# Where the next tile's rows and the next expert's weights are prepared within a step of a routed expert network

## The diff under test

For each of the three compute engines, the work on tile n's rows moves from the middle of the work on tile n-1 to the start of step n. The two gate/up units of the arriving expert are prepared right after it, ahead of the SiLU and hf of tile n-1; before, ScalarE did one in the middle and one at the end of the step, and VectorE did one at the end of the step and the other in the middle of the next. The down weights move from behind the four SiLU (or hf) to behind the first two. The operations, their shapes and their number are the same.

```diff
 # ScalarE, in step(i, c)
-                    if has(i, c, 0) and not has(i, c, 1):
-                        rows_high(i, c)
+                    if has(i, c, 0):
+                        t, h, u = at(i, c)
+                        act.wait_ge(k_T, t + 1)
+                        wait(act, k_GU, FQ * (t - 1))
+                        act.activation(xH[:, u], bT[u][:, 0:DC * TS].rearrange("p (c s) -> p c s", c=DC), ACT.Copy,
+                                       scale=XS).then_inc(a_x, 1)
+                    if arriving(i, c):
+                        high(act, 2 * (UN * i + c + 1))
+                        high(act, 2 * (UN * i + c + 1) + 1)
...
-                            if f == FB - 1:
-                                if has(i, c, 0):
-                                    rows_high(i, c)
-                                if arriving(i, c):
-                                    high(act, 2 * (UN * i + c + 1))
-                        if arriving(i, c):
-                            down_high(act, UN * i + c + 1)
+                            if f == FB - 1 and arriving(i, c):
+                                down_high(act, UN * i + c + 1)
                         act.wait_ge(v_h, FC * (t + 1))
                         wait(act, k_D, t - 1)
                         act.activation(hH[:, u], hf[:], ACT.Copy).then_inc(a_h, 1)
...
-                    if arriving(i, c):
-                        high(act, 2 * (UN * i + c + 1) + 1)
 # TensorE, in step(i, c)
-                    if has(i, c, 0) and not has(i, c, 1):
-                        turn(i, c)
+                    if has(i, c, 0):
...
+                        mm.then_inc(k_T, 1)
...
                             mm.then_inc(k_GU, 1)
-                            if q == 0 and has(i, c, 0):
-                                turn(i, c)
 # VectorE, in step(i, c)
-                    if has(i, c, 0) and not has(i, c, 1):
-                        rows_low(i, c)
+                    if has(i, c, 0):
...
+                    if arriving(i, c):
+                        low(dve, 2 * (UN * i + c + 1))
+                        low(dve, 2 * (UN * i + c + 1) + 1)
...
-                            if f == FB - 1:
-                                if has(i, c, 0):
-                                    rows_low(i, c)
-                                if arrived(i, c):
-                                    low(dve, 2 * (UN * i + c) + 1)
-                        if arriving(i, c):
-                            down_low(dve, UN * i + c + 1)
+                            if f == FB - 1 and arriving(i, c):
+                                down_low(dve, UN * i + c + 1)
                         dve.wait_ge(a_h, t + 1)
                         dve.tensor_tensor(hL[:, u], hf[:], f32(hH[:, u]), ALU.subtract).then_inc(v_l, 1)
...
-                    if arriving(i, c):
-                        low(dve, 2 * (UN * i + c + 1))
```

More of the change, by code:

```diff
@@ L1142, in arriving @@
             return isinstance(i, int) and UN * i + c + 1 < E
-        def arrived(i, c):
-            return isinstance(i, int) and 0 < UN * i + c < E
         def wait(eng, s, value):
@@ L1260, in _ @@
                 down_high(act, 0)
[L1262 to L1267, removed]
                 def step(i, c):
@@ L1337, in _ @@
                 kept = {}
[L1339 to L1348, removed]
                 def step(i, c):
@@ L1353, in step @@
                     e1, e2 = two_experts(pe, i, c, kept)
-                    if has(i, c, 0) and not has(i, c, 1):
-                        turn(i, c)
+                    if has(i, c, 0):
+                        t, h, u = at(i, c)
+                        x4, h4 = c % XR, i + c // XR
+                        pe.wait_ge(l_x[x4], 16 * TH * (h4 + 1))
+                        wait(pe, v_x, t - 1)
+                        for s in range(TH):
+                            for k in range(DC):
+                                mm = pe.transpose(bT[u][:, TS * k + 128 * s:TS * k + 128 * (s + 1)],
+                                                  xt[:, x4, s, 128 * k:128 * (k + 1)], ident[:])
+                        mm.then_inc(k_T, 1)
                     if has(i, c, 1):
@@ L1504, in _ @@
                 down_low(dve, 0)
[L1506 to L1518, removed]
                 kept = {}
@@ L1523, in step @@
                     e1, e2 = two_experts(dve, i, c, kept)
-                    if has(i, c, 0) and not has(i, c, 1):
-                        rows_low(i, c)
+                    if has(i, c, 0):
+                        t, h, u = at(i, c)
+                        x4, h4 = c % XR, i + c // XR
+                        dve.wait_ge(a_x, t + 1)
+                        dve.scalar_tensor_tensor(out=xL[:, u], in0=bT[u][:, 0:DC * TS].rearrange("p (c s) -> p c s", c=DC),
+                                                 scalar=XS, in1=xH[:, u], op0=ALU.mult, op1=ALU.subtract
+                                                 ).then_inc(v_x, 1)
+                        dve.wait_ge(l_x[x4], 16 * TH * (h4 + 1))
+                        wait(dve, a_y, TH * (t - UN + 1))
+                        dve.tensor_tensor(both_w[:, c % UN], xt[:, x4, :, DIM:ROWW],
+                                          which[:, bass.ds(TH * t, TH), :], ALU.mult).then_inc(v_b, 1)
+                        dve.wait_ge(v_b, t + 1)
+                        dve.tensor_reduce(wt[:, c % UN, :], both_w[:, c % UN], AX.X, ALU.add).then_inc(v_w, 1)
+                    if arriving(i, c):
+                        low(dve, 2 * (UN * i + c + 1))
+                        low(dve, 2 * (UN * i + c + 1) + 1)
                     if has(i, c, 1):
```

## The program it belongs to

```python
x = x + tanh(g_xattn[0]) * xattn(layernorm(x), ctx_768, ...)
xf = layernorm(x).reshape(n, 256)
probs = softmax(xf @ router_w.T)            # only the top 2 of 8 kept, renormalised
g = einsum("nd,edf->nef", xf, gate_w) + gate_b
u = einsum("nd,edf->nef", xf, up_w) + up_b
h = silu(g) * u
expert_out = einsum("nef,efd->ned", h, down_w) + down_b
y = einsum("ne,ned->nd", probs, expert_out)
return x + tanh(g_ffn[0]) * y
```

## Baseline

| what | value |
|---|---|
| median of three runs (lowest to highest) | 594.54 us (589.54 to 596.52) |
| the profiled execution: its time, its span | 594.54 us, 592.8 us |
| TensorE matmul busy (PE) | 489.4 us, 83% |
| TensorE weight load busy (PEld) | 438.6 us, 74% |
| VectorE busy (DVE) | 427.1 us, 72% |
| ScalarE busy (ACT) | 340.4 us, 57% |
| GpSimd busy (POOL) | 290.5 us, 49% |
| share of L1369, the gate and up matmuls, in the chain that ended last | 18% |

### Its profile

The page is one execution under the profiler, slowest core; times in us unless marked ns, Lnnn a source line. Parts: engine busy times, 40 slices in busy tenths (PEclk is TensorE's granted clock), DMA queues, the critical chain, the costliest instruction groups (busy, mean ns, idle before and its releaser), DMA issues. The chain is left out here.

```text
span 592.8 us, 15127 instructions
## 1 busy us (share of the span) xinstructions
PE 489.4 (83%) x4723; PEld 438.6 (74%) x4724; DVE 427.1 (72%) x902; ACT 340.4 (57%) x638; POOL 290.5 (49%) x252
## 2 busy tenths in 40 slices
PE   4874989999999999999989841689899999999920
PEld 3763888887888888888877631479889999999920
DVE  5963689999889999989998658487876554545410
ACT  4731556677576667666665673477775545455510
POOL 9403555456635456545456420605556766555440
PEclk9986899999999999999995955589999999999985
DMA  8677456655466455635331267757743443343233
GB/s 205 180 193 148 98 109 171 169 163 125 113 167 163 107 153 122 184 93 147 87 81 33 71 214 238 243 168 201 188 84 67 74 71 51 57 69 53 30 43 124
DMA packets 69023, 74.88 MB, mean 126 GB/s; under 512 B 28745, under 2 KB 57249, under 8 KB 68785
## 3 DMA queue, kind: packets, MB, share of 16 engines
q1 hardware_dynamic: 60912, 63.23, 40.0%
q0 software_dynamic: 8064, 11.06, 11.5%
HBM read 42.51 MB, written 14.98 MB: 97 GB/s over the span
## 5 line engine op out<-in xcount | busy, mean ns | idle before, releaser
L358 POOL TENSOR_TENSOR PL<-PT 125x448 f16<-125x448 f32 x96 | 100.6, 1051 | 134.6 <-ACT PT L489 134.6
L489 ACT ACTIVATE PT<-bank 125x448 f32<-125x448 f32 x192 | 104.0, 544 | 90.5 <-PE bank L623 89.5
L781 DVE TENSOR_REDUCE mx<-bank 112x1 f32<-112x375 f32 x256 | 130.9, 542 | 32.4 <-PE bank L608 31.0
L1239 POOL DMA_INDIRECT acc_scr<-ys,slot_row x42 | 66.9, 1594 | 82.7 <-ACT ys L1304 73.7
L608 PE MATMUL bank<-KS,QS 97*112 97x376 f32 x256 | 91.5, 378 | 13.2 <-DVE mx L781 10.6
L623 PE MATMUL bank<-QS,KS 98*125 98x256 f32 x384 | 84.3, 305 | 7.6 <-DMA QS<-nm 6.5
L1531 DVE SCALAR_TENSOR_TENSOR hf<-bank,ub,sg 128x256 f32<-128x256 f32 x84 | 38.4, 482 | 50.8 <-ACT sg L1281 50.7
L623 PEld LDWEIGHTS bank<-QS,KS 98*125 98x125 f32 x384 | 67.1, 195 | 8.9 <-DMA QS<-nm 7.0
L1369 PE MATMUL bank<-xH,GH 128*128 128x256 f16 x336 | 66.0, 279 | 6.3 <-issue 2.4
L1369 PE MATMUL bank<-xH,GL 128*128 128x256 f16 x336 | 65.7, 278 | 0.0
L1369 PE MATMUL bank<-xL,GH 128*128 128x256 f16 x336 | 65.7, 278 | 0.0
(11 more groups left out here) (215 smaller groups left out, 1083.4 us busy)
## 6 DMA issues: line engine op xcount, KB each, us to landing
KS<-kH SPq DMA_DIRECT2D x128, 94.0 KB, 2.2
KS<-kL SPq DMA_DIRECT2D x64, 94.0 KB, 2.2
QS<-q_scr SPq DMA_DIRECT2D x96, 56.0 KB
ctx_sb<-in_ctx SPq DMA_DIRECT2D x16, 281.2 KB
wsq<-in_L_ffn_gate_w SPq DMA_DIRECT2D x8, 512.0 KB, 3.8
wsq<-in_L_ffn_up_w SPq DMA_DIRECT2D x8, 512.0 KB, 4.4
w_raw<-in_L_ffn_gate_w SPq DMA_DIRECT2D x8, 512.0 KB, 4.5
w_raw<-in_L_ffn_up_w SPq DMA_DIRECT2D x8, 512.0 KB, 3.8
```

What stands on the lines that cost most here:

```text
L358: pool.tensor_tensor(PL[:, 2 * k:2 * k + 2, :, 0:N], PT[:, 2 * k:2 * k + 2, :, 0:N], PH[:, 2 * k:2 * k + 2, :, 0:N], ALU.subtract).then_in ...
L489: act.activation(PT[:, 2 * k:2 * k + 2, :, 0:N].rearrange("p a e i -> p (a e) i"), psST[k % 2][0:JP].rearrange("p (a i) -> p a i", i=NI)[: ...
L781: dve.tensor_reduce(mx[:, hd:hd + 1], psS[hd % 2][0:N, 0:M], AX.X, ALU.max).then_inc(v_max, 1)
L1239: pool.indirect_dma_start(acc_scr, bass.IndirectOffsetOnAxis(ap=slot[:, TH * t + k:TH * t + k + 1].bitcast(U32), axis=0), ys[:, u, k, :], ...
```

## Forecast, written ahead of the run

VectorE was taken to set the pace in steps 2 to 6, TensorE from step 7. Five steps 6 us, step 1 1, passage 0.7 to 1, put at about 8.5 in all: 603 us, range 597.5 to 609.

## Measured

New time over old: 1.0066, so slower.

The kernel after takes 599.18 us (median of 20 runs, 594.92 to 603.97), the kernel before 594.6 us (median of 20, 588.92 to 600.74). The ratio is 1.0066, with a 95% interval of 1.0041 to 1.0093: slower by 3.9 us (0.0066 x 594.6), where 8.5 were forecast. The ratio leaves out the executions that lie over 1.5% above the fastest of their kernel, so it isn't the quotient of the two medians.

What follows compares the result with a forecast made beforehand.

Steps and rivals of the forecast that it cites:

- nothing covers hH: another 1.1 us of idle time: Steps 2 to 6: down_low now stands amid the hf operations, so VectorE idles another 1.1 us while ScalarE makes hH.
- the length of the step: Steps 2 to 6, where weights arrive: from 9.56 us to about 10.7 us, or 1.1 to 1.3 more each.
- step 1, which also loses its cover, gives 1: Step 1: hH is no longer covered there either, which adds 1 us.
- step 2 counted like the rest: Step 2, first of the five arriving steps 2 to 6: 1.1 to 1.3 us longer, like the others.
- the way to the other side: Start of the tiles: early preparation frees buffers, TensorE starts tile 1 sooner, saving 2 to 3 us; 592 us in all.
- the fifth step: Step 6, last of the arriving steps 2 to 6: 1.1 to 1.3 us longer; the five together give 6 us.
- 0.7 to 1 more: Passage to step 7: the hf that TensorE waits for comes behind xL instead of ahead, adding 0.7 to 1 us.
- TensorE has no work in hand there: Steps 1 to 6 and the passage to step 7: TensorE can't make up the delays, so about 8.5 us reach the end.

Runs made afterwards that it cites:

- the second execution: Kernels before and after, both unchanged, each profiled once more: 592.77 us before and 604.72 us after.

## Review

### Why the prediction was right in its main cause and twice too large

**The main cause.** The kernel is slower because down_low no longer fills the time in which VectorE waits for ScalarE's hH. A pause of 1.12 us stands ahead of hL in every step in which weights arrive, where before had none (from step 7 on both kernels have one, in time that TensorE doesn't wait for). VectorE before, between the last hf and hL (which follows at 417.96):

```profile
415.97 0.87 DVE L1531 SCALAR_TENSOR_TENSOR hf<-bank,ub,sg 128x256 f32<-128x256 f32 x2
416.77 1.23 DVE L1043 TENSOR_TENSOR DL<-DL,DH 128x1024 fp32r<-128x1024 f32 x1
```

With the down weights alone put back behind the four hf operations, the pause is gone, the arriving step falls from 10.69 to 9.55 us, and the kernel takes 0.9975 of before instead of 1.0066, 5.4 us less. Three arriving steps, from the first to the fourth ys, take 28.66 us with it, as before the change, against 32.07 after. The prediction had this: "nothing covers hH: another 1.1 us of idle time".

The Trainium skill, page "PSUM — Partial Sum Buffer", section "Engine vs sequencer instructions", states the rule: "ScalarE/VectorE/GpSimdE queues are strict FIFO." The trace agrees: TensorE had the down products that the next ys reads ready long before 408.87 us, and VectorE still stood idle for 1.12 us ahead of hL and did that ys at 410.01. TensorE's timeline after, the last down matmuls of that ys:

```profile
403.02 0.63 PE L1367 MATMUL misc<-DH,hL 128*128 x4
```

**Right: the length of the step.** The forecast was 7.95 us of work, 1.6 of waiting behind ys and 1.1 ahead of hL, about 10.7 us; 10.69 was measured in both executions. The pause behind ys stayed, with xH in place of the SiLU as its releaser. With only the rows moved, the steps were 9.5 to 9.9 us long and the kernel not slower (0.9943 of before): the rows' new place costs nothing in these steps. Where TensorE is always busy nothing changed, as forecast: from the down products of tile 6 to the end it took 102.71 us after and 102.98 before.

**Wrong: "step 1, which also loses its cover, gives 1", and step 2 counted like the rest.** Together they were to cost about 2.2 us; the first ys, counted from the first transposes of the tiles, came 0.43 us earlier in the first pair of executions and 0.19 later in the second. The pause is there in both steps. But the prediction added a new idle time without asking what idle time the moved work would fill. At the start VectorE had plenty, waiting for tile 0's SiLU. VectorE before:

```profile
379.80 1.28 DVE L1036 SCALAR_TENSOR_TENSOR GL<-w_raw,sc,GH 128x1024 f16<-128x1024 f32 x1
384.83 0.94 DVE L1531 SCALAR_TENSOR_TENSOR hf<-bank,ub,sg 128x256 f32<-128x256 f32 x2 [3.75 <-ACT sg L1281]
...
393.23 0.88 DVE L1531 SCALAR_TENSOR_TENSOR hf<-bank,ub,sg 128x256 f32<-128x256 f32 x2 [1.07 <-ACT sg L1281]
```

VectorE after:

```profile
380.62 1.28 DVE L1036 SCALAR_TENSOR_TENSOR GL<-w_raw,sc,GH 128x1024 f16<-128x1024 f32 x1
383.46 1.28 DVE L1036 SCALAR_TENSOR_TENSOR GL<-w_raw,sc,GH 128x1024 f16<-128x1024 f32 x1 [1.57 <-ACT GH L1024]
385.47 0.94 DVE L1514 SCALAR_TENSOR_TENSOR hf<-bank,ub,sg 128x256 f32<-128x256 f32 x2 [0.72 <-ACT sg L1277]
```

Between its first xL and its first ys VectorE idled 6.49 us before (1.03 + 3.75 + 1.07 + 0.29 + 0.35) and 4.87 after (1.57 + 0.72 + 0.34 + 1.12 + 1.12), 1.62 less, although it waits twice for hH. Of that, 1.19 went into one low part more that it has done by then (six instead of five), and 0.43 is what the first ys gained. With the new order in steps 0 and 1 alone, the first ys came at 23.85 us, 2.5 and 2.0 us earlier than in the two executions of before; about 1 us of this is a load of weights that landed sooner there.

The small cost of the start isn't all the order's doing. Before, TensorE waited 2.29 us ahead of tile 1 for the low part of unit 3 (the up weights of expert 1), and its clock then fell, so that the first half of tile 1 took 4.25 us, where such a half behind a wait takes 2.81 at the full clock. Before, TensorE's timeline and a window inside the fall (length, busy time, granted clock, DMA share, GB/s):

```profile
388.03 0.43 PE L1369 MATMUL bank<-xH,GH 128*128 128x256 f16 x2 [2.29 <-DVE GL L1036]
```

```profile
390.00:392.00 2.00, 2.00 (x11) 0.50 0.46 176
```

After, it waited 1.29 us there and kept its clock. It did not begin tile 1 sooner, which the prediction had named as the way to the other side ("lets TensorE start tile 1 sooner"): 13.13 us after the first transposes before (12.62 in the second execution), 13.25 after (13.33). What the early low parts won was used up, since the transposes of tile 1 now stand ahead of tile 0's products and wait 2.70 us for the tile's rows, and tile 0's products begin 4.73 us after the first transposes instead of 2.62. An estimate from VectorE's waits: without the fall the 1.07 and 0.29 us that it waited for tile 1's SiLU before (1.29 in the second execution) would go, and the first ys of before would come at about 25.0 and 24.5 us, 0.9 to 1.5 us ahead of that after. So the filled idle time makes the start cheaper than forecast, and the fall of the clock makes it look free; how often executions of before have the fall, and so how the two divide in the timed runs, stays open.

**Wrong: the fifth step, counted beside the "0.7 to 1 more" at the passage to step 7.** Step 6 and the passage were to cost about 2 us together; from the fourth ys to the down products of tile 6 it was 0.82 (20.70 for 19.88). TensorE's wait for VectorE ends ahead of tile 6, in the middle of step 6. The chain that ended last before, in the order tile 6 first half, second half, down of tile 5, tile 7 first half:

```profile
435.38 2.81 PE bank L1369 x24
438.62 2.62 PE bank L1369 x24
441.25 2.85 PE misc L1384 x24
444.10 2.64 PE bank L1369 x24
```

and after, with both halves in one row:

```profile
438.14 5.43 PE bank L1354 x48
443.56 2.85 PE misc L1367 x24
446.85 5.24 PE bank L1354 x48
```

Before, tile 6 started when its second low part was done (435.18), 5.47 us after the fourth ys; after, when the first two hf of tile 5 were done (437.90), 6.75 us after it. That is 1.28 us of cost. The pause ahead of hL in step 6 comes later than both and delays nothing, since TensorE has 5.43 us of tile 6 in hand. And the transposes now run while TensorE waits, not between the halves, which gives 0.45 back (from the start of tile 6's products to the down products behind them it is 441.25 - 435.38 = 5.87 us before and 443.56 - 438.14 = 5.42 after). 1.28 less 0.45 leaves 0.83, the 0.82 measured. Once tile 6 has begun TensorE goes on to tile 7 without a wait in both kernels, so the price of 1.1 to 1.3 us for the pause of step 6 wasn't paid, and "TensorE has no work in hand there" was wrong for it. The 0.82 is of the size of the other term, which said that the hf that TensorE waits for would come behind xL. TensorE does wait for a later hf; what holds it up, though, is one low part more (1.2 us) ahead of it, not xL alone.

**The sum, as it was.** -0.43 at the start, +3.41 in steps 3 to 5, +0.82 up to tile 6, -0.27 in the rest: +3.53 us in the first pair of traces, 3.9 by the clock. The forecast's terms, 6 for five steps, 1 for step 1 and 0.7 to 1 at the end, add up to 7.7 to 8.0 and not to the 8.5 that it used. Of the five steps three were paid in full (3.41 us, 1.14 each); step 2 and step 1 came to about nothing together, and step 6 with the passage to 0.82.

### What to carry to other kernels

Work that an engine does between handing something over and getting it back is a cover, and it has a value only there: before moving it, find the wait that it hides and price it (1.12 us a step here, about the length of the partner's operation, 1.06). When work is pulled earlier, count the idle time that it fills in the steps where the pipeline is still filling, as well as the idle time that it leaves behind. And count steps up to the last one whose output the pacing engine really waits for, not up to the last one in which the operation occurs.
